# A cross-attention stage with its queries, keys and values computed one batch ahead

## The diff under test

The queries, keys and values of batch k+1 are computed in step k, the first norm of batch k+2 is turned in step k, and the confidences are those of batch k-3 (they were k-2). The PSUM banks 4 to 7 are shared out in another way, the second half of the exponentials is turned at the end of the same step, and every engine gets a new order. The running count (line 825 before) becomes a `scalar_tensor_tensor` with a multiplication by 1.0. The first expert's pieces are rounded and split in odd steps from step 5 (they were even ones from step 4), at the start of GpSimd's step. The amount of arithmetic is the same.

```diff
-    ps_qk, ps_v = bank4[:, :].rearrange("p (m s) -> p m s", m=2 * KD), bank4[:, 0:DM]
-    ps_t0, ps_xt, ps_rt = bank5[:, :], bank5[:, 0:DM], bank5[:, DM:2 * DM]
-    ps_t1, ps_x2t, ps_z = bank6[:, :], bank6[:, 0:DM], bank6[:, DM:DM + E]
-    ps_att, ps_y = bank7[:, 0:DM].rearrange("p (m s) -> p m s", m=KD), bank7[:, DM:2 * DM]
-    ps_slot = bank7[:, 0:2 * E]
+    ps_v, ps_t1, ps_z = bank4[:, 0:DM], bank4[:, :], bank4[:, DM:DM + E]
+    ps_xt, ps_rt, ps_slot = bank5[:, 0:DM], bank5[:, DM:2 * DM], bank5[:, 0:2 * E]
+    ps_qk, ps_x2t = bank6[:, :].rearrange("p (m s) -> p m s", m=2 * KD), bank6[:, 0:DM]
+    ps_att, ps_y, ps_t0 = bank7[:, 0:DM].rearrange("p (m s) -> p m s", m=KD), bank7[:, DM:2 * DM], bank7[:, :]
...
         # GpSimd
         def step(k):
+            if 5 <= k and k % 2 == 1 and (k - 5) // 2 < GU_PIECES:
+                split_piece((k - 5) // 2)
             if is_row(k - 1):
                 rstd_2(k - 1)
-            if k % 2 == 0 and is_row(k + 2):
-                rstd_1((k + 2) // 2)
+            if k % 2 == 0 and is_row(k + 4):
+                rstd_1((k + 4) // 2)
...
-            if 4 <= k and k % 2 == 0 and k // 2 - 2 < GU_PIECES:
-                split_piece(k // 2 - 2)
...
         # ScalarE, new order
         def step(k):
             if is_row(k - 1):
                 turned_1(k - 1)
+            if 5 <= k and k % 2 == 1 and (k - 5) // 2 < GU_PIECES:
...
+                round_piece(act, gu_piece(0, (k - 5) // 2), gu_hi)
+            if is_row(k - 1):
+                sums_turned(k - 1)
+            if is_row(k):
+                exponents(k, 0)
+            if is_row(k - 3):
+                confidence(k - 3)
+            if is_row(k):
+                exponents(k, 1)
+            if is_row(k + 1):
+                values(k + 1)
+            if is_row(k + 2):
+                norm_1_turned(k + 2)
             if is_row(k - 2):
                 norm_2_turned(k - 2)
...
             if is_row(k):
+                turned_0(k)
...
         # TensorE, new order (the old one is in the functions above)
         def step(k):
             if is_row(k):
                 scores(k)
             if is_row(k + 1):
                 keys(k + 1)
...
+            if is_row(k - 1):
+                sums_turned(k - 1)
+            if is_row(k - 1):
+                attended(k - 1)
+            if is_row(k + 1):
+                queries(k + 1)
+            if is_row(k - 3):
+                confidence(k - 3)
+            if back_pair(k) is not None:
+                slots(back_pair(k))
             if is_row(k - 1):
                 attention_out(k - 1)
             if is_row(k + 1):
                 values(k + 1)
+            if is_row(k + 2):
+                norm_1_turned(k + 2)
+            if is_row(k - 2):
+                norm_2_turned(k - 2)
             if is_row(k):
                 pe.wait_ge(exp_ok, 2 * k + 1)
...
+                after(pe, x1_ok, k)
                 weights_turned(k, 0, ps_t0, t0_ps)
+            if is_row(k + 1):
+                masks(k + 1)
+            if is_row(k):
+                pe.wait_ge(exp_ok, 2 * k + 2)
+                pe.wait_ge(v_ok, min(k + 2, B))
+                after(pe, ez_ok, k - 3)
+                weights_turned(k, 1, ps_t1, t1_ps)
...
         # VectorE
             def running():
-                c.mark(dve.tensor_tensor(run[:, 0, :], run[:, 1, :], oh_b[:, 1, :], ALU.add))
+                c.mark(dve.scalar_tensor_tensor(run[:, 0, :], run[:, 1, :], 1.0, oh_b[:, 1, :], ALU.mult, ALU.add))
...
         # VectorE, new order; back[...] and front[...] are the pieces of weigh_up and choose
         def step(k):
...
+            if is_row(k):
+                tops(k)
...
+            back[0]()
+            if is_row(k + 3):
+                norm_1(k + 3)
+            if is_row(k - 1):
+                attended(k - 1)
+            back[1]()
             if is_row(k - 2):
                 norm_2(k - 2)
+            if is_row(k + 1):
+                queries_keys(k + 1)
...
                 residual(k - 1)
-            front[7]()
+            front[3]()
+            if is_row(k + 5):
+                stats_1(k + 5)
             if is_row(k - 1):
                 stats_2(k - 1)
...
+            if is_row(k):
+                sums(k)
+            front[7]()
+            if is_row(k):
+                sums_wide(k)
+            front[8]()
```

More of the change, by code:

```diff
@@ L313, in sync @@
         load_mask(1)
+        load_x(5)
         load_gu(sp, 0, 0)
@@ L318, in step @@
                 load_ctx(k + 3)
-            if is_row(k + 5):
-                load_x(k + 5)
+            if is_row(k + 6):
+                load_x(k + 6)
             if k % 2 == 0 and is_row(k + 4):
@@ L418, in gpsimd @@
         pool.wait_ge(const_pool, 15)
+        rstd_1(1)
         biases()
         def step(k):
+            if 5 <= k and k % 2 == 1 and (k - 5) // 2 < GU_PIECES:
+                split_piece((k - 5) // 2)
             if is_row(k - 1):
                 rstd_2(k - 1)
-            if k % 2 == 0 and is_row(k + 2):
-                rstd_1((k + 2) // 2)
+            if k % 2 == 0 and is_row(k + 4):
+                rstd_1((k + 4) // 2)
             if k % 2 == 0 and is_row(k + 2):
                 additive_mask((k + 2) // 2)
-            if k % 2 == 0 and is_row(k):
+            if k % 2 == 1 and is_row(k - 1):
                 tokens(k // 2)
@@ L494, in step @@
         def step(k):
-            if is_row(k):
-                norm_1_turned(k)
             if is_row(k - 1):
                 turned_1(k - 1)
+            if 5 <= k and k % 2 == 1 and (k - 5) // 2 < GU_PIECES:
+                if k == 5:
+                    act.wait_ge(gu_ld[0], 16)
+                round_piece(act, gu_piece(0, (k - 5) // 2), gu_hi)
[11 more added lines that the diff above has]
+                norm_1_turned(k + 2)
             if is_row(k - 2):
                 norm_2_turned(k - 2)
[L501 to L508, removed]
             if is_row(k):
-                exponents(k, 0)
-                exponents(k, 1)
+                turned_0(k)
             if front_pair(k) is not None:
                 ratios(front_pair(k))
[L514 to L517, removed]
         values(0)
+        norm_1_turned(0)
+        norm_1_turned(1)
         for k in STEPS:
@@ L529, in turned, with norm_1_turned, norm_2_turned, bias_through_out @@
             ins.then_inc(done, 1)
+        def norm_1_turned(b):
+            pe.wait_ge(xn_ok, b + 1)
+            if b == 1:
+                pe.wait_ge(xnt_ok, 1)
+            after(pe, rt_ok, b - 2)
+            if back_pair(b - 2) is not None:
+                pe.wait_ge(slot_ok, back_pair(b - 2) + 1)
+            turned(ps_xt, xn[:, b % 2, :], xt_ps)
+        def norm_2_turned(b):
+            pe.wait_ge(xn2_ok, b + 1)
+            pe.wait_ge(qk_ok, min(b + 4, B))
+            after(pe, x2t_ok, b)
+            turned(ps_x2t, rows[:, b // 2 % ROWS_RING, b % 2, 0, :], x2t_ps)
+        def bias_through_out():
+            pe.wait_ge(const_ld, 16 * N_CONST)
+            for kk in range(KD):
+                ins = pe.matmul(ps_y, b_cols[:, 2 * KD + kk:2 * KD + kk + 1].to_broadcast([P, P]),
+                                wo_s[:, kk, :], start=(kk == 0), stop=(kk == KD - 1))
+            ins.then_inc(bias_ps, 1)
         def keys(b):
@@ L535, in keys @@
             after(pe, qk_ok, b)
+            after(pe, x2t_ok, b - 3)
             for m in range(KD):
@@ L543, in values @@
                 pe.wait_ge(wv_ld, 16)
+            after(pe, t1_ok, b - 1)
+            after(pe, ez_ok, b - 3)
             for kk in range(KD):
@@ L549, in queries @@
             pe.wait_ge(xnt_ok, b + 1)
-            pe.wait_ge(v_ok, b + 1)
             if b == 0:
@@ L582, in sums_turned @@
             pe.wait_ge(rinv_ok, 2 * b + 2)
-            after(pe, xnt_ok, min(b + 2, B))
+            pe.wait_ge(xnt_ok, min(b + 3, B))
+            after(pe, slot_ok, (b - 5) // 2 + 1)
             for m in range(KD):
@@ L590, in attended @@
             pe.wait_ge(t1_ok, b + 1)
-            after(pe, x1_ok, b)
-            if back_pair(b + 1) is not None:
-                pe.wait_ge(slot_ok, back_pair(b + 1) + 1)
+            pe.wait_ge(v_ok, b + 1)
             for m in range(KD):
@@ L611, in slots @@
             pe.wait_ge(oh_ok, q + 1)
-            pe.wait_ge(x1_ok, min(2 * q + 4, B))
+            pe.wait_ge(rt_ok, min(2 * q + 5, B))
             pe.matmul(ps_slot, ltri[:, :], oh_b[:, :, :].rearrange("p b e -> p (b e)"), start=True, stop=False)
@@ L618, in confidence @@
             pe.wait_ge(x2t_ok, b + 1)
+            pe.wait_ge(t1_ok, min(b + 3, B))
+            after(pe, ez_ok, b)
             pe.matmul(ps_z, ones[:, :], bias3[:, DM:NB], start=True, stop=False)
@@ L625, in step @@
             if is_row(k):
[L626 to L647, removed]
                 scores(k)
[L649 to L652, removed]
             if is_row(k + 1):
@@ L655, in step @@
             if k == 0:
[L656 to L660, removed]
```

(96 more changed lines are left out.)

## What the kernel has to compute

```python
# cross-attention, per batch
q, k, v = layernorm(x) @ Wq + bq, ctx @ Wk + bk, ctx @ Wv + bv
w = softmax(where(mask == 0, -1e10, q k^T / sqrt(32)))          # per head
x = x + tanh(g_xattn) * ((w v) @ Wo + bo)
# mixture of experts
h = layernorm(x)
bids = sigmoid(h @ conf_w.T + conf_b) * wealth                  # 8 experts
top_bids, selected = top_k(bids, 2)
combine = sum(one_hot(selected, 8) * softmax(top_bids)[..., None], axis=2)
expert_e(h) = (silu(h @ gate_e.T) * (h @ up_e.T)) @ down_e.T
x = x + tanh(g_ffn) * sum_e combine_e * expert_e(h)
```

## Baseline

| what | value |
|---|---|
| time, median of 3 runs | 577.25 us (573.37 to 579.39) |
| profiled execution, its time | 573.88 us |
| profiled execution, span | 572.1 us |
| PE busy | 508.0 us, 89% |
| DVE busy | 285.0 us, 50% |
| ACT busy | 250.9 us, 44% |
| POOL busy | 209.6 us, 37% |
| mean granted TensorE clock | 0.969 of full speed |

### One profiled run, no edit

The page is one execution under the profiler, slowest core; times in us unless marked ns, Lnnn a source line. Parts: engine busy times, 40 slices in busy tenths (PEclk is TensorE's granted clock), DMA queues, the critical chain, the costliest instruction groups (busy, mean ns, idle before and its releaser), DMA issues.

```text
span 572.1 us, 12012 instructions
## 1 busy us (share of the span) xinstructions
PE 508.0 (89%) x3223; PEld 417.3 (73%) x3224; DVE 285.0 (50%) x708; ACT 250.9 (44%) x660; POOL 209.6 (37%) x238
## 2 busy tenths in 40 slices
PE   4899998999823989899999999998999999999990
PEld 3677777777612878778888888887788888888870
DVE  1656777776662784943333333349333333333330
ACT  1467666765612874832323232357423232323220
POOL 6221545644262674742121212138722121212121
PEclk9999999999965999999999999999999999999996
DMA  8543222211125885821111112174111112111111
GB/s 276 200 150 120 67 76 75 76 56 39 39 102 191 290 292 193 292 58 28 28 28 28 28 28 28 28 208 150 28 28 28 28 28 28 28 28 28 28 20 18
DMA packets 27003, 49.86 MB, mean 87 GB/s; under 512 B 3296, under 2 KB 23904, under 8 KB 24928
## 3 DMA queue, kind: packets, MB, share of 16 engines
q1 hardware_dynamic: 17968, 32.18, 16.7%
q0 software_dynamic: 7296, 9.47, 9.6%
q10 hardware_dynamic: 1712, 7.88, 4.3%
HBM read 36.76 MB, written 12.75 MB: 87 GB/s over the span
## 4 chain that ended last, share of the span: by engine, by line
PE 76%; DVE 6%; issue 6%; ACT 5%; DMA 3%; POOL 2%; SPq 0%; DVEq 0%; POOLq 0%; ACTq 0%
PE ps_g L1074 19%; PE ps_u L1074 19%; PE ps_y L1090 11%; PE ps_t L1080 5%; PE ps_y L1089 5%; PE bank L555 3%; ACT pr L459 3%; DVE qk_t L701 2%; PE bank L578 2%; POOL expert_rows L408 2%; PE bank L545 2%; PE bank L538 2%; PE ps_s L571 1%; PE bank L607 1%; PE ps_x L1064 1%
## 5 line engine op out<-in xcount | busy, mean ns | idle before, releaser
L1227 DVE TENSOR_TENSOR act_s<-silu,ps_u 128x512 f32<-128x512 f32 x76 | 52.1, 686 | 176.8 <-ACT silu L1151 176.8
L1151 ACT ACTIVATE silu<-ps_g 128x512 f32<-128x512 f32 x76 | 45.4, 597 | 190.5 <-PE ps_u L1074 190.5
L1090 PE MATMUL ps_y<-w_dn,a_hi 128*128 (+1 forms) x312 | 117.8, 406 | 1.0 <-DVE y_ring L1238 1.0
L1291 POOL CAST ids<-meta 128x1 int32 x39 | 10.2, 261 | 201.0 <-DVE y_ring L1238 191.3
L1089 PE MATMUL ps_y<-w_dn,a_lo 128*128 (+1 forms) x273 | 79.6, 292 | 0.0
L1275 POOL DMA_INDIRECT out<-y_out,ids x40 | 64.2, 1604 | 30.7 <-POOL y_out L1292 30.4
L1074 PE MATMUL ps_g<-w_hi,x_hi 128*128 128x512 f32 x152 | 62.3, 410 | 8.1 <-DVE x_lo L1222 8.1
L1090 PEld LDWEIGHTS ps_y<-w_dn,a_hi 128*128 128x128 f32 x312 | 58.8, 189 | 9.8 <-DVE y_ring L1238 1.2
L1074 PE MATMUL ps_u<-w_hi,x_hi 128*128 128x512 f32 x152 | 60.7, 400 | 0.0
L1074 PE MATMUL ps_g<-w_hi,x_lo 128*128 128x512 f32 x152 | 60.7, 399 | 0.0
L1074 PE MATMUL ps_u<-w_lo,x_hi 128*128 128x512 f32 x152 | 60.5, 398 | 0.0
(11 more groups left out here) (155 smaller groups left out, 910.7 us busy)
## 6 DMA issues: line engine op xcount, KB each, us to landing
raw<-in_w_experts SPq DMA_DIRECT2D x8, 2048.0 KB, 8.2
raw<-in_w_experts ACTq DMA_DIRECT2D x7, 1024.0 KB, 5.0
xb<-expert_rows SPq DMA_DIRECT2D x39, 129.0 KB, 2.0
x_all<-in_x SPq DMA_DIRECT2D x16, 128.0 KB, 3.4
out<-x SPq DMA_DIRECT2D x16, 128.0 KB, 1.7
ctx_s<-in_ctx_t SPq DMA_DIRECT2D x15, 128.0 KB, 2.3
expert_rows<-pad_rows SPq DMA_DIRECT2D x8, 129.0 KB, 2.6
mask_s<-in_mask SPq DMA_DIRECT2D x8, 128.0 KB, 2.6
```

Of the source, the lines that this page charges most:

```text
L1090: ins = pe.matmul(ps_y2[:, :], a_hi[c][:, n, :], w, start=(k == 0), stop=(k == KI - 1))
L1151: act.activation(silu[c][:, :], ps_g[c][:, :], ACT.Silu).then_inc(silu_ok, 1)
L1227: dve.tensor_tensor(act_s[c][:, :], silu[c][:, :], ps_u[c][:, :], ALU.mult).then_inc(act_ok, 1)
```

## Expected

TensorE's own work, about 7.7 us, was to bound each attention step, taken as 8.0. Fifteen steps at 0.87 us give 13, less perhaps 1 for prologue and tail: 12 to 14 us off, 564 us, range 557 to 572.

## On the chip

New time over old: 0.9682, so faster.

The kernel after the change takes 555.91 us (median of 4 runs, 555.43 to 556.99); the kernel before, on the same chip, 575.99 us (573.37 to 579.39). The ratio is 0.9682, with a 95% interval of 0.9646 to 0.9717: faster by 3.2%. The span of the profiled execution went from 572.1 to 554.5 us, 17.6 us less.

The account below looks back on a forecast made before the run.

Parts of the forecast that it names:

- The main cause: Attention stage: TensorE stands for same-step results; the queries' and keys' copy is 0.70 us of the step's chain, 0.75 with signals.
- The second copy: Attention step: the turned exponentials' copy stands on TensorE's chain for 0.60 us, some 0.75 with signals, and would run beside matmuls.
- The 0.3 us a step for late waits and more semaphores: Attention step: allowance for waits met late and added semaphores, taking TensorE's own 7.7 us to 8.0 us.
- the step of 8.0 us: Attention stage: forecast length of one step after the change, against 8.87 us before.
- the 7.7 us: Attention step: TensorE's own work left after the change, about 7.7 us by its weight loads, without the pipeline's tail.
- The first three steps: Start of the attention stage: counted among fifteen equal steps, each gaining 0.87 us, 13 us together.
- The prologue and the tail: Attention stage's ends: prologue longer by about 1 us and confidences a step later take perhaps 1 us back; scatter tail unchanged.
- The long steps: Attention stage: every second step long, L825 taking 1.99 us beside GpSimd's 2.35 us subtraction; two steps 18.17 us.
- The other side: Attention stage: VectorE holds each step near 8.9 us, later confidences lengthen the tail; about 581 us, slower at chance 0.05.

## Looking back

### Why the prediction was right in direction and main cause, and too small in size

The prediction was 564 us, 12 to 14 us off, with 557 to 572 as its range. It started from 577.25 us for the kernel before. Measured were 555.9 us, 1.1 us below the range, beside 576.0 for the kernel before; the measured ratio of 0.9682 would make 558.9 us of 577.25. The profiled span fell by 17.6 us. So the gain was larger than forecast by a third or more.

- **The main cause was named, and is shown.** The gain was to come from copies that TensorE stood still for, the queries' and keys' above all. With only the queries' matmuls and their copy put back directly ahead of the scores, the new banks, early keys and values and all other orders kept, the kernel took 570.7 us against 555.9: 13.9 of the 17.3 us gained between first and last scores went back. The main cause of the result is that the queries are computed a batch ahead, so that neither their copy (0.70 us) nor that of their input stands between TensorE and its next matmul. The 13.9 us is an upper figure: TensorE's weight loads stood 0.97 us a step for the copy there, and 0.58 us in the kernel before, with 0.27 us more for the input.
- **The second copy was named, and is the smaller one.** One added wait forced TensorE to stand for the copy of the turned exponentials again. It stood 0.55 us a step, and the kernel took 563.9 us, 7.3 us more between first and last scores. In the kernel before this wait was 0.27 to 0.54 us. The 0.75 us that the prediction gave this copy is its length on the chain; what TensorE loses is less, since the masks' matmuls (0.44 us) are issued during it. The same holds for the queries' copy: 0.75 us long, 0.58 us of standing, because the turned norm and sums were issued behind the queries.
- **The 0.3 us a step for late waits and more semaphores was not needed in a clean step, and the step of 8.0 us came out by luck.** The prediction took TensorE's own work as 7.7 us a step and added 0.3. The clean step is 7.68 us, without a piece of another engine on its chain. But four of the 15 steps are still long (8.56 us), so the mean of the last twelve is 7.97 us. It meets the forecast of 8.0 because the hold in the long steps, 3.5 us in all, took what the allowance had set aside for late waits, 12 x 0.3 = 3.6 us. That the 7.7 us comes from the weight loads does not bear a check: without their waits these come to 7.14 us in both kernels, and the rest of the 7.68 us is three stops of the loads, 0.2 us each at most, during which the matmuls go on.
- **The first three steps were taken like the others, and this is the larger part of the miss.** They gained 5.3 us and not 3 x 0.87 = 2.6. In the first steps of the old order scores, maxima, exponentials, masks, queries and the queries' copy wait for one another in a ring of 8.41 us. Taking the queries out shortens the ring directly: with the queries late again the first three steps took 25.2 us, against 25.6 before and 20.3 after the change. The other twelve steps gained 0.99 us each and not 0.87, as they had been 8.96 us long and not the mean of 8.87: 11.9 us for the 10.4 forecast.
- **The prologue and the tail were charged some 1 us, and cost nothing.** The first scores start at 16.0 us as before (16.1), and from the last scores to the first expert matmul it is 29.3 us and not 29.4.
- **The long steps: a wrong reading.** The prediction took every second step as long, and took it that writing the small sum of VectorE (L825, 1.99 us for 0.15) in another form and moving GpSimd's subtraction would rid these steps of their hold. Only four of the 15 steps are long. With the form alone changed in the kernel before, the time was the same (ratio 1.0001, still 1.99 us). In the kernel after, the subtraction holds the first norm instead (2.48 us for 0.41), and the long steps cost 0.88 us each, 3.5 us in all. With the subtraction done by VectorE, the norm took 0.41 us everywhere and the span fell by 3.4 us to 551.1. So the change could have gained some 3 us more; as the sum went, this error hid the unneeded allowance.
- **The other side did not come.** The prediction's way to a slower kernel, 581 us, was VectorE holding each step near 8.9 us and a longer tail. VectorE was busy for 76 of 92 us after the change (68 before) and held TensorE only in the four long steps, and the tail kept its length.

### What to carry to other kernels

When one engine is the bound, look for the places where it stands for a result that only the same step makes: what it stands there is what an order can win. A step whose results are all made ahead can run without any such place, as the one of 7.68 us did. A copy's length on the chain is not what the engine loses by it; look at what it issues meanwhile. A pipeline's first steps have little other work to fill with and can gain more than the later ones, so forecast them apart. And before an instruction that takes ten times its usual time is rewritten, look at what another engine is doing in that very interval, and where the operands of both lie: here the delay went to the next VectorE instruction with its inputs in SBUF, in whatever form it was written, and went away when the work changed its engine.

### What the runs showed of the hardware

While GpSimd subtracted two float32 tiles in SBUF (2.34 to 2.37 us), a VectorE instruction with all its inputs in SBUF took until the subtraction's end or 0.3 us longer, in each of four cases: a `tensor_tensor` on 8 bf16 numbers a row (1.99 us for 0.15), a `scalar_tensor_tensor` on the same (1.99), a `tensor_scalar` on 256 float32 (2.48 for 0.41) and a `scalar_tensor_tensor` on these (2.62 for 0.48). With the subtraction on VectorE, the copy that GpSimd started within a hundredth of a microsecond of it was the one held (1.27 us for 0.19).

Not every VectorE instruction is held. The expert stage of both kernels has the same kind of subtraction on GpSimd, and in the middle of it VectorE instructions with one input in PSUM (`ps_u`, `ps_y`) take their usual time, while a copy of two numbers a row from SBUF, 0.16 us elsewhere, takes 0.82 us and ends with the subtraction (175.51 and 175.48). The timeline of the kernel after:

```profile
172.81 2.67 POOL L116 TENSOR_TENSOR w_dn<-raw,w_dn 128x1024 fp32r<-128x1024 f32 x1 [12.76 <-ACT w_dn L112]
174.09 0.69 DVE L1263 TENSOR_TENSOR act_s<-silu,ps_u 128x512 f32<-128x512 f32 x1 [0.86 <-ACT silu L1187]
174.69 0.82 DVE L1256 COPY meta<-xb 128x2 f32 x1
...
176.42 0.48 DVE L1274 SCALAR_TENSOR_TENSOR y_ring<-ps_y,meta,y_part 128x256 f32 x1
```

The last line lies within a second subtraction (175.84 to 178.24). So an order could put a VectorE instruction that reads PSUM beside GpSimd's subtraction; no run here tried it in the attention stage.

The Trainium skill, page "SBUF — State Buffer", section "Who interferes with whom", says that VectorE and GpSimd share one pair of SBUF ports as an exclusive lock: a VectorE instruction in a two-port mode, or one with two SBUF inputs beside a GpSimd instruction that reads SBUF, blocks or is blocked for the whole instruction, and the order of issue decides which. These traces agree: `tensor_scalar` is by that page among the operations that can enter a two-port mode, the other held forms have two SBUF inputs, and writing the norm in one form for the other did not help (556.3 us against 555.9); both directions of the hold were seen. Which engine issued first cannot be read where the two start within a hundredth of a microsecond.

The order of a shared PSUM bank's readers can cost more than is left of a reordering's gain: with the queries late, moving the values' four matmuls ahead of the projection brought them up to 0.9 us before the confidences' copy out of the same bank, and took the kernel from 570.7 to 585.5 us, 2% above the kernel before the change.
